# Last sequence's score stores moved into the attention cores, and the causal core's four scores by query set apart

## The diff under test

The stores of the last sequence's queries and keys, and the load of sequence 1, are moved from the projection stage into both core stages; `stacks.store` is what stood in the projection stage, as a method. In the causal core the four scores by query of a step are issued one by one, with other work of TensorE between them.

```diff
@@ qkv_stage, sync
-                for b in range(SEQS):
+                for b in range(SEQS - 1):
                     for m in range(QK):
 
                         sp.wait_ge(qk_lo, count(QK * b + m + 1))
-                        for x, rows in enumerate(ROWS_OF):
-                            n = rows.stop - rows.start
-                            parts = (qk_parts[:, m, x].unsqueeze(1).to_broadcast([P, n, SEQ]) if m < DC
-                                     else qk_parts[:, m, 0:n])
-                            sp.dma_start(stack_rows(b, m, rows), parts).then_inc(stored[m], 16)
-                        if 1 <= b <= 2:
+                        stacks.store(sp, b, m)
+                        if b == 1:
 
                             sp.wait_ge(stored[m], count(16 * STORES * b))
-                    if 1 <= b <= 2:
+                    if b == 1:
                         stacks.load(sp, b - 1)
@@ class Stacks
+    def store(self, sp, b, m):
+        by_row = self.scratch[b, m // DC].rearrange("(r m d) h t -> m r (d h) t", m=DC, d=HD // DC)[m % DC]
+        for x, rows in enumerate(self.ROWS_OF):
+            n = rows.stop - rows.start
+            parts = (self.parts[:, m, x].unsqueeze(1).to_broadcast([P, n, SEQ]) if m < DC else self.parts[:, m, 0:n])
+            sp.dma_start(by_row[rows].rearrange("r p t -> p r t"), parts).then_inc(self.stored[m], 16)
@@ causal_attention_stage, sync
+                stacks.wait_stored(sp, 1)
+                stacks.load(sp, 1)
                 shift_rows(0)
                 for group in range(GROUPS):
                     b, g = place(TPS * group)
+                    if b == 0:
+                        stacks.store(sp, SEQS - 1, g)
                     if group + 1 < GROUPS:
                         shift_rows(group + 1)
@@ causal_attention_stage, tensor
-                def score(step, p):
+                def score(step, *heads):
                     b, g = place(step)
                     i = QUERY_TILE[step % TPS]
-                    if step % TPS == 0 and p == 0:
+                    if step % TPS == 0 and 0 in heads:
                         stacks.wait_quad(pe, b, g)
-                    for j in (2 * p, 2 * p + 1):
+                    for j in heads:
                         n = 4 * step + j
...
                 for t in range(-LEAD, STEPS + 3):
-                    for p in range(2):
-                        if 0 <= t < STEPS:
-                            score_by_key(t, p)
-                        if t + LEAD < STEPS:
-                            score(t + LEAD, p)
-                        if p == 0 and 2 <= t < STEPS + 2:
-                            mix(t - 2)
+                    keys, queries = 0 <= t < STEPS, t + LEAD < STEPS
+                    if queries:
+                        score(t + LEAD, 0)
+                    if keys:
+                        score_by_key(t, 0)
+                    if queries:
+                        score(t + LEAD, 1)
+                    if 2 <= t < STEPS + 2:
+                        mix(t - 2)
                     if (t + 3) % 4 == 0 and 0 <= t + 3 < STEPS:
                         turn_minima((t + 3) // 4)
                     if (t - 6) % 4 == 0 and t >= 6:
                         turn_back((t - 6) // 4)
+                    if queries:
+                        score(t + LEAD, 2)
+                    if keys:
+                        score_by_key(t, 1)
+                    if queries:
+                        score(t + LEAD, 3)
@@ attention_stage, sync
+                stacks.wait_stored(sp, 1)
+                stacks.load(sp, 1)
+                for m in range(2 * D // P):
+                    stacks.store(sp, SEQS - 1, m)
                 for b in range(2, SEQS):
 
                     stacks.wait_stored(sp, b)
```

More of the change, by code:

```diff
@@ L371, in qkv_stage @@
         n_loads = len(w_parts) + QK + 1
[L373 to L378, removed]
         def by_dim(w, c, at):
@@ L577 @@
     SHIFT = 2
+    ROWS_OF = (slice(0, 3), slice(3, 5), slice(5, 6))
     def __init__(self, nc, ctx, name, qk_scratch, shifted):
```

## The program it belongs to

```python
h = _L0_tok_ref(x, L0_tok_weight)
h = h + _L0_attn_ref(_layernorm(h), ...)     # causal
h = h + _L0_ffn_ref(_layernorm(h), ...)
h = h + _L1_attn_ref(_layernorm(h), ...)     # relative bias, not causal
h = h + _L1_ffn_ref(_layernorm(h), ...)

# causal attention
q, k, v = (split_heads(x @ W + b) for W, b in ((Wq, bq), (Wk, bk), (Wv, bv)))
att = jnp.einsum('bhtd,bhsd->bhts', q, k) * (1.0 / math.sqrt(Dh))
att = jax.nn.softmax(jnp.where(causal[None, None], att, -jnp.inf), axis=-1)
o = jnp.einsum('bhts,bhsd->bhtd', att, v)
```

## Baseline

| what | value |
|---|---|
| median of three runs | 1454.49 us |
| profiled execution, own time / span | 1460.34 us / 1458.6 us |
| busy share of the span: TensorE, VectorE, ScalarE | 74%, 52%, 44% |
| causal core: first score by query / first keyed score / last score by query | 204.1 us / 219.4 us / 365.7 us |
| core with relative bias: first / last score | 950.0 us / 1221.8 us |
| share of the 16 transfer engines, 160 to 204 us | 1.00 to 1.11 |
| the same, 216 to 366 us | 0.01 to 0.30 |
| loads `attn_q`, `attn_k` (1536 KB each), median from issue to landing | 10.2 us, 15.8 us |
| granted clock of TensorE (1 is full), 184 to 220 us / 230 to 366 us | 0.50 / 1.00 |

### Its profile

The page is one execution under the profiler, slowest core; times in us unless marked ns, Lnnn a source line. Parts: engine busy times, 40 slices in busy tenths (PEclk is TensorE's granted clock), DMA queues, the critical chain, the costliest instruction groups (busy, mean ns, idle before and its releaser), DMA issues. The chain is left out here.

```text
span 1458.6 us, 23986 instructions
## 1 busy us (share of the span) xinstructions
PE 1082.2 (74%) x7606; PEld 715.6 (49%) x7607; DVE 757.6 (52%) x1972; ACT 636.4 (44%) x1219; POOL 223.3 (15%) x331
## 2 busy tenths in 40 slices
PE   0005739989565099999999618289999996589998
PEld 0005603333255067676676417267777774545554
DVE  2457547777185622222222167388888886453432
ACT  2443515665301023333323125389999995132221
POOL 4002002333342022222222111000000001410000
PEclk9999859999765599999999958689999998789999
DMA  9942962210393100101101045910321002000000
GB/s 352 429 188 80 271 196 67 67 45 2 112 367 59 36 29 29 36 29 36 33 32 33 17 141 187 281 52 19 72 52 38 2 2 58 5 1 15 14 14 15
DMA packets 71416, 128.15 MB, mean 88 GB/s; under 512 B 18461, under 2 KB 58981, under 8 KB 68005
## 3 DMA queue, kind: packets, MB, share of 16 engines
q1 hardware_dynamic: 66820, 114.76, 24.5%
q0 software_dynamic: 4512, 12.33, 2.7%
HBM read 92.40 MB, written 34.47 MB: 87 GB/s over the span
## 5 line engine op out<-in xcount | busy, mean ns | idle before, releaser
L974 DVE CUSTOM_DVE_ANT_0 attn_core_neg<-attn_core_ps_s,neg_rel 128x512 f32<-128x512 f32 x256 | 169.4, 688 | 45.8 <-PE attn_core_ps_s L876 45.7
L932 ACT ACTIVATE attn_core_prob<-attn_core_neg,attn_core_row_min 128x512 f32<-128x512 f32 x256 | 176.4, 719 | 34.0 <-DVE attn_core_row_min L974 33.7
L885 PE MATMUL attn_core_ps_t<-ident,attn_core_prob 128*128 128x128 f32 x1024 | 162.4, 282 | 12.0 <-ACT attn_core_prob L932 11.9
L885 PEld LDWEIGHTS attn_core_ps_t<-ident,attn_core_prob 128*128 128x128 f32 x1024 | 118.1, 142 | 58.4 <-ACT attn_core_prob L932 47.6
L1560 ACT ACTIVATE experts_h_t<-experts_ps_t,b1c 128x128 f32<-128x128 f32 x312 | 84.7, 383 | 136.2 <-PE experts_ps_t L1511 136.2
L1499 PE MATMUL experts_ps_h<-w_all,experts_x_t 128*128 x312 | 142.9, 601 | 1.2 <-ACT experts_x_t L1551 0.6
L1518 PE MATMUL experts_ps_y<-w_all,experts_h_t 128*128 x624 | 141.2, 379 | 2.1 <-ACT experts_h_t L1560 2.1
L797 DVE CUSTOM_DVE_ANT_0 attn_core_junk<-attn_core_ps_s,neg_causal 128x256 bf16<-128x256 f32 (+3 forms) x256 | 115.7, 489 | 42.7 <-PE attn_core_ps_s L689 39.2
L1518 PEld LDWEIGHTS experts_ps_y<-w_all,experts_h_t 128*128 128x128 f32 x624 | 115.6, 190 | 16.9 <-issue 2.8
L1585 DVE COPY experts_h<-experts_ps_h 128x512 f32<-128x512 f32 x78 | 54.0, 692 | 130.3 <-PE experts_ps_h L1499 130.3
L876 PE MATMUL attn_core_ps_s<-attn_k,attn_q 96*128 96x512 bf16 x256 | 98.8, 387 | 28.2 <-PEq L82 27.8
(11 more groups left out here) (255 smaller groups left out, 1805.9 us busy)
## 6 DMA issues: line engine op xcount, KB each, us to landing
embed_ring<-in_L_tok_weight SPq DMA_DIRECT2D x16, 2000.0 KB, 14.7
w_all<-in_L_ffn_w SPq DMA_DIRECT2D x16, 1024.0 KB, 12.7
qk_scratch<-attn_qk_parts SPq DMA_DIRECT2D x32, 384.0 KB, 4.6
attn_q<-qk_scratch SPq DMA_DIRECT2D x6, 1536.0 KB, 10.2
attn_k<-qk_scratch SPq DMA_DIRECT2D x6, 1536.0 KB, 15.8
qk_scratch<-attn_qk_parts SPq DMA_DIRECT2D x32, 256.0 KB, 4.7
qk_scratch<-attn_qk_parts SPq DMA_DIRECT2D x32, 128.0 KB, 4.7
combine_y<-y_rows SPq DMA_DIRECT2D x4, 1024.0 KB, 7.9
```

The source lines that it names most:

```text
L885: last = nc.tensor.transpose(ps_t[slot][:, kt * P:(kt + 1) * P], prob[:, slot, kt * P:(kt + 1) * P], ident[:])
L932: nc.scalar.activation(prob[:, slot, 0:width[i]], neg[:, slot, 0:width[i]], ACT.Exp, bias=row_min[:, slot:slot + 1], scale=-1.0).then_inc( ...
L974: nc.vector.tensor_tensor_reduce(neg[:, slot, 0:width[i]], ps_s[n % 2][:, 0:width[i]], neg_bias[:, lo:lo + width[i]], 1.0, BIG, ALU.add, A ...
```

## Measured

The kernel now needs 1.6% less time.

The changed kernel takes 1431.96 us, median of four runs (1429.92 to 1434.12), beside 1455.15 us (1454.44 to 1457.18) of the kernel before: ratio 0.9839, 95% interval 0.9821 to 0.9857. That is 23 us faster. The two profiled executions, 1460.34 us before and 1434.12 us after, are 26.2 us apart.

What follows compares the result with a forecast made beforehand. Bounds: engines waiting at each projection stage's end for SyncE's stores and load, and TensorE and VectorE waiting for each other over two score banks. 12.5 + 11.5 - 2 + 4 = 26 us off 1454.49 gives 1428.5 us, range 1419 to 1438.

Steps and rivals of the forecast that it cites:

- two boundaries between projection and core stage: Where projection ends and a core starts, VectorE's idle mostly goes once stores and load move: 12.5 and 11.5 us gained.
- second term: Boundary before the second attention: of VectorE's 14.7 us idle, less 2.5 and about 0.6 for the first score, 11.5 go.
- The shift rows behind the moved load: Start of the causal core: first shift rows queue behind the load of sequence 1, landing 16 us after issue; 2 us charged.
- The step that missed: Steady causal core: scores set apart let TensorE run a keyed pair while a bank is lowered; 4 us gained.
- The gap counts: Waits in 150 us of steady causal work: VectorE 37.6 us for scores, TensorE's loads 36.9 us for VectorE to free banks.
- The strongest way to the other side: Causal core: early transposes stall TensorE, shift rows wait, 1.6 us in each of 16 groups; about 1458 us; chance of slower 0.03.

## Looking back

### Why the prediction was right, and which step of it missed

The forecast was 1428.5 us with a range of 1419 to 1438; 1431.96 us was measured, a gain of 23 us where 26 were forecast. The sum had four terms: 12.5 and 11.5 us for the two boundaries between projection and core stage, 2 us off for transfers that queue behind the moved load, and 4 us for the new order of TensorE's work.

- **Main cause of the gain: the last sequence's stores no longer hold the two projection stages open.** The prediction read 12.5 and 11.5 us from VectorE's idle stretches at the boundaries, less 2.5 us that belong to the barrier and, at the second, 0.6 us for the first score. The stretches fell from 15.03 to 2.27 us and from 14.71 to 2.40 us, 25.1 us together. With the moved transfers alone and TensorE's old order the kernel took 1431.09 us, ratio 0.9827 (0.9808 to 0.9845), the whole gain. With the load of sequence 1 put back in the projection stages and only the stores moved, the first boundary stayed at 2.27 us and the kernel took 1434.62 us, ratio 0.9846, so moving the stores is enough. How much the load queued ahead of them had lengthened their issue was not tested. This step was right, its second term 0.8 us too small, as all that was left there was 2.40 us and not 3.1.
- **The shift rows behind the moved load: 2 us charged, 0.7 us measured.** The shift rows are the small transfers of minima that the first keyed score waits for. That score came 16.4 us after the first score by query; with the load kept in the projection stage it came after 15.7 us. The other 0.4 us against the kernel before (15.3 us) belong to the new order of TensorE's work: with that order alone, and the load in its old place, it was 15.7 us too. That a score by query now stands ahead of the first keyed pair is the likeliest reason; it was not tested by itself.
- **The step that missed: "I count 0.25 us per group of four steps, 16 groups: 4 us" gained by setting the scores apart.** The period of a group, the spacing from one pair of shift rows to the next, became 0.29 us longer, 10.26 to 10.55 us. The new order alone in the kernel before took 1462.7 us, ratio 1.0035 (1.0021 to 1.0049), a loss of 5 us. The separation by itself does gain: with all transposes in the middle of the step the group takes 10.55 us with the scores apart and 10.89 us with the scores in pairs, 0.34 us. The price of the transposes is what the prediction had too small: moved to the middle they cost 0.63 us with the scores in pairs (10.26 to 10.89 us), and the transposes back alone 0.49 us with the scores apart (10.06 to 10.55 us). The prediction named these transposes as a cost and looked at what they wait for. In the group looked at they wait for nothing: what they cost is their own time on TensorE, about 0.5 us between value products and third score, where VectorE and ScalarE are both out of work. VectorE got the third score 1.85 us after the value products began instead of 1.59, and ScalarE the keyed pair after 2.07 us instead of 1.43.
- **The gap counts misled.** The prediction rested its 4 us on two sums of waits over 150 us of steady work, 37.6 us of VectorE for scores and 36.9 us of TensorE's loads for score banks. In the changed kernel they were 32.6 and 53.8 us; but 19.5 us in which TensorE's loads had waited for banks of keyed scores were gone. A wait that moves from one instruction to another in the same list is neither time gained nor time lost; the period of the loop is.
- **The two ends of the keyed part hide most of the loss in the profiles.** The steady loss, 0.29 us in some 13 groups, would be 3.8 us, but first to last keyed score grew by only 1.2 us, 161.4 to 162.6 us. With the transfers moved and the old order it took 159.5 us, so there the new order costs 3.1 us. The kernel before ran its old order 1.9 us slower than that, and the rows that differ are those of the granted clock: it rose from 0.50 to 1.00 only 6.3 us after the first keyed score (4.5 us with the transfers moved), and fell to 0.50 once more from 369.1 to 372.5 us, which it did in neither of the others; the last stretch, from the tenth pair of shift rows, took 72.5 us instead of 71.2. One execution of each kernel was profiled, so whether that fall belongs to the kernel before or to this execution is open.
- **Luck in the total.** A step forecast at 4 us gained cost 3 to 5 us. The boundaries gave 1.1 us more and the first shift rows cost 1.3 us less than forecast, which hid half of it. By the measured terms the sum is 25.1 less 0.7 less 3 to 5, that is 19 to 21 us; the medians are 23 us apart, so 2 to 4 us of the gain have no place in the sum, and the runs do not say whose they are. With a range of 19 us the total could not have told the new order's sign.
- **The strongest way to the other side** was shift rows stuck behind load and stores, and stalled transposes, 1.6 us in each of 16 groups. The first half is real, but once and not in every group: with the load issued behind the first shift rows instead of ahead of them TensorE stood 5.7 us for one pair of rows and the kernel took 1443.62 us in a single run. In the order of the change it did not come about in more than the 0.7 us.

Open is the exact size of the new order's loss in time. The periods say 3 to 4 us and the traces of the keyed part 3.1; the new order alone showed 5 in its median; and the changed kernel's ratio lies 0.0012, under 2 us, above that of the moved transfers alone, with overlapping intervals.

### What to carry to other kernels

Read a stage boundary from the last instruction of every engine, the one that issues transfers too: where that one is still issuing into full queues while the others idle, moving its last stores over the boundary can gain the idle stretch less the barrier, here 12.8 of 15.0 us and 12.3 of 14.7. Put a small transfer that the loop waits for either ahead of large ones or far enough behind them, and look at each later one of its kind too. When an in-order engine's list is rearranged, find the place in the loop where its consumers are out of work, and keep out of it what nobody waits for; judge by the period of the loop, not by the sum of waits.

### What the runs showed of the hardware

Three stores issued in a row in the changed kernel's causal core took SyncE 1.9 to 2.3 us, 0.6 to 0.8 us each. The 12 stores of the last sequence in the kernel before, issued behind the load of sequence 1 with the transfer engines at a share of 1.00 or more, took it 17.49 us, one of them alone 7.90 us, so here the backlog of the queue became time of the engine that issues. The pairs of 4 KB shift rows landed 1.7 us after issue at the median, and one behind load and stores after 9.2 us. The kernel before and the one with the new order alone are the same program up to the first boundary, yet the same last instruction of VectorE ended at 188.78 us in the one profiled execution and at 186.57 us in the other. That is as much as the effects inside the causal core; they had to be read inside the stage.
